# A Mamba block with a mixture of experts: expert tiles of two sizes, shared banks, and a router moved ahead of the scans

## The diff under test

The expert tiles get two sizes: 31 of 256 slots and 9 of 128, interleaved in a fixed order, with an expert's last odd 128 slots in a short tile; the router computes the places for this. The two halves of an expert's down product, and of the MLP's second product, go to one PSUM bank and are read by one instruction. The router's transposes and scores stand in the prologue, the top two are found by two maxima instead of pairwise comparisons, and scatters are spread at 1.5 steps each. Of the last block's products fewer are added by GpSimd and more accumulated by TensorE. For the last three of eight output blocks VectorE weights the gathered rows by the gates, in place of products with diagonal matrices. VectorE puts some other work between a scan and its product. The decays are still written to PSUM. The diff, cut:

```diff
-TILES = (2 * BATCH * SEQ + NE * (SLOTS - 1)) // SLOTS
-ZTILES = TILES + 1
+UNITS = 2 * BATCH * SEQ // P + NE - 1
+PAIRS = (UNITS - NE) // 2
+TILES = UNITS - PAIRS
...
-GROUPS = [((1,) * NS,) * 2] + [((4,) * 4,) * 2] * (NB - 2) + [((4,) * 4, (2,) * 8)]
+GROUPS = [((1,) * NS,) * 2] + [((4,) * 4,) * 2] * (NB - 2) + [((4,) * 3 + (1,) * 4, (2,) * 2 + (1,) * 12)]
...
+FIRST = """A.LOADX A.XR A.TR0 A.TR1 R.TX00 R.TX01 L.L1 L.L2 L.L3 A.IN0 A.IN1 L.L4 L.L5 L.L6 L.L7 L.ROOT L.ZERO
+ A.CV0a A.CV0b A.CV0c A.TH0 A.IN2 A.CV1a A.CV1b A.CV1c A.TH1 A.IN3 A.SL0 R.LG0 A.CV2a A.CV2b A.CV2c A.TH2 A.SL1
+ A.CV3a A.CV3b A.CV3c A.TH3 A.SL2 A.SL3 L.XN A.XD A.BOUT A.DT0 A.DT1 A.DT2 A.DT3 R.TX10 R.TX11 R.LG1 A.SPE A.SPL
+ R.TX20 R.TX21 R.LG2 R.TX30 R.TX31 R.LG3 A.DTA0 A.DTU0 A.DTA1 A.DTU1 R.TX40 R.TX41 R.LG4 R.TX50 R.TX51
+ R.LG5 R.TX60 R.TX61 R.LG6 R.TX70 R.TX71 R.LG7"""
-R_STEP, R_AT = 1, 10
-M_WORK = ["UP0", "UP1", "UP2", "UP3", "MT", "DN0", "DN1", "NEXT"]
-M_FROM, M_TO = 52, NK - 38
-D_STEPS = [{"GA": M_TO + 2 + 8 * g, "MX": M_TO + 11 + 8 * g} for g in range(5)] + [
-    {"GA": NK + 2, "MX": NK + 16}, {"GA": NK + 10, "MX": NK + 36}, {"GA": NK + 16, "MX": NK + 48, "FI": NK + 52}]
+R_AT = 5
+M_ORDER = sorted(range(TILES), key=lambda i: (i + 0.5) / PAIRS if i < PAIRS else (i - PAIRS + 0.5) / (TILES - PAIRS))
+def size(i):
+    return 2 if M_ORDER[i] < PAIRS else 1
+def m_work(i):
+    return ["UP%d" % u for u in range(2 * size(i))] + ["MT"] + ["DN%d" % r for r in range(size(i))] + ["NEXT"]
+M_FROM, M_TO = 62, NK - 38
+D_VECTOR = 5
+D_STEPS = [{"GA": M_TO + 1 + 7 * g, "MX": M_TO + 11 + 7 * g} for g in range(5)] + [
+    {"GA": NK + 2, "MX": NK + 16}, {"GA": NK + 10, "MX": NK + 36}, {"GA": NK + 16, "MX": NK + 54, "FI": NK + 59}]
+VECTOR_WORK = ("RO", "CV", "SL", "YE", "Z0", "Z1", "Z2", "Z3", "OU", "RC", "M1", "AD", "FI")
+BETWEEN = ("CV", "YE", "OU", "M2")
...
     for t in range(AT):
-        out[R_AT + 9 + t].append(("R", "SC%d" % t, None))
+        out[R_AT + 9 + t * 3 // 2].append(("R", "SC%d" % t, None))
...
@@ TensorE: up products of a tile, then its down products in one bank
-                        for r in range(2):
-                            hc = 2 * pair + r
-                            last = products(dst[:, r * SLOTS:(r + 1) * SLOTS], lambda k: w1v[:, k, hc * P:hc * P + P],
-                                            lambda k: xsT[:, k, :], KC)
+                        for j in range(BT // cols):
+                            hc = int(name[2]) * (BT // cols) + j
+                            last = products(dst[:, j * cols:(j + 1) * cols], lambda k: w1v[:, k, hc * P:hc * P + P],
+                                            lambda k: xsT[:, k, 0:cols], KC)
...
+                    last = products(bank(key)[:, r * DM:r * DM + DM], lambda k: hid[:, 0, k, r:size(i) * P:size(i)],
+                                    lambda k: w2[:, k, :], HC)
+                    if r == size(i) - 1:
+                        last.then_inc(*is_full(key))
...
@@ VectorE: the top two
-                    nc.vector.tensor_tensor(c4, other, this, ALU.is_gt)
-                    step(nc.vector.tensor_tensor(t4, other, this, ALU.is_equal))
-                    step(nc.vector.tensor_tensor(t3, t3, eb, ALU.mult))
...
-                    step(nc.vector.tensor_tensor(cmp, cmp, tie, ALU.add))
-                    step(nc.vector.tensor_reduce(rank, cmp.rearrange("p (t f) -> p t f", f=NE), AX_X, ALU.add))
...
+                    step(nc.vector.tensor_reduce(best, by_te(left), AX_X, ALU.max))
+                    step(nc.vector.tensor_tensor(by_te(mask), by_te(left), over_e(best), ALU.is_equal))
+                    step(nc.vector.tensor_tensor(mask, mask, place, ALU.mult))
+                    step(nc.vector.tensor_reduce(red, by_te(mask), AX_X, ALU.max))
+                    step(nc.vector.tensor_tensor(by_te(mask), by_te(place), over_e(red), ALU.is_equal))
...
@@ VectorE: the product of a scan is owed, and given before or after the next piece of other work
+            def do(kind, name, i):
+                if kind == "S":
+                    chore(kind, name, i)
+                elif kind == "L" or name[:2] in VECTOR_WORK or name in ("M201", "M211"):
+                    if name[:2] not in BETWEEN:
+                        product()
+                    chore(kind, name, i)
+                    product()
...
@@ VectorE: the last three combinations
+                elif kind == "D" and name[:2] == "AD":
...
+                            nc.vector.scalar_tensor_tensor(out=dst, in0=gy[b][:, k, t, :],
+                                                           scalar=gates[:, k, i * NT + t:i * NT + t + 1], in1=dst,
+                                                           op0=ALU.mult, op1=ALU.add).then_inc(d_add, 1)
```

More of the change, by code:

```diff
@@ L153, in events @@
         out[at["GA"]].append(("D", "GA", g))
+        for i in range(2 * NT):
+            out[at["GA"] + (i * 7 // 8 if g < 5 else 0)].append(("D", "G%d" % i, g))
         out[max(at["GA"], D_STEPS[g - 2]["MX"] + 3) if g >= 2 else at["GA"]].append(("D", "LD", g))
@@ L159, in events @@
         out[fi + 1].append(("D", "ST", g))
-    work = [(w, t) for t in range(TILES) for w in M_WORK]
+    work = [(w, t) for t in range(TILES) for w in m_work(t)]
     other = [sum(cost(kind, name) for kind, name, i in slot) for slot in out]
@@ L180, in steps @@
     later = LATER.get(engine, {})
-    return [(k, e) for k, q, e in sorted((k + later.get(kind, 0), q, (kind, name, i))
+    return [(k, e) for k, q, e in sorted((k + later.get(name[:2] if kind == "C" else kind, later.get(kind, 0)), q, (kind, name, i))
                                          for q, (k, kind, name, i) in enumerate(EVENTS))]
@@ L186, in program @@
     return [e for k, e in steps(engine)]
-PROLOGUE = [("A", name, 0) for name in FIRST_A]
+PROLOGUE = [(kind, name, 0 if kind == "A" else None) for kind, name in (e.split(".") for e in FIRST.split())]
 def reader(kind, name, i):
@@ L195, in reader @@
         return "dve", (kind, "SL" + name[2], i)
+    if kind == "C" and name[:2] == "M2":
+        return "dve", (kind, "M2%s1" % name[2], i)
     if kind == "C" and name[:2] != "T1":
         return "dve", (kind, name, i)
+    if kind == "M" and name == "DN0":
+        return "act", (kind, "DN%d" % (size(i) - 1), i)
     if kind == "R" and name in ("LG", "BL"):
@@ L224, in bank_uses @@
             take(key)
-        elif kind == "C" and name[:2] in ("Z0", "Z1", "Z2", "Z3", "OU", "T1", "M1", "M2"):
+        elif kind == "C" and name[:2] in ("Z0", "Z1", "Z2", "Z3", "OU", "T1", "M1", "M2") and key[1] not in ("M201", "M211"):
             take(key)
@@ L235, in bank_uses @@
             take(("M", "START", 1))
-        elif kind == "M" and name != "NEXT" and key != ("M", "MT", TILES - 1):
+        elif kind == "M" and name not in ("NEXT", "DN1") and key != ("M", "MT", TILES - 1):
             take(key)
@@ L322, in mamba_moe @@
         x1_flat = x1[:, :, :].rearrange("p t d -> p (t d)")
-        EARLY, GATEB, RED, CNT, COUNTS, NTILE, ENDS, BASE, STEPS, TI, EF = 0, 64, 72, 104, 112, 240, 248, 256, 264, 280, 328
-        earlier = x1_flat[:, EARLY:EARLY + NE * NE]
+        GATEB, RED, STEPS, TI, EF, EO, ECMP, PLACE, SMALL = 64, 72, 104, 136, 176, 216, 256, 576, 832
+        place = x1_flat[:, PLACE:PLACE + AT * NE]
         gateb = x1_flat[:, GATEB:GATEB + NE]
         red = x1_flat[:, RED:RED + AT]
[L327 to L334, removed]
+        n_units, n_pairs, n_odd, pair_end, odd_end, odd_off, pair_more, limit = (
+            x1_flat[:, SMALL + i * NE:SMALL + i * NE + NE] for i in range(8))
+        odd_from = x1_flat[:, SMALL + 8 * NE:SMALL + 8 * NE + 1]
+        steps = x1_flat[:, STEPS:STEPS + AT]
+        ti = x1_flat[:, TI:TI + TILES]
+        ef = x1_flat[:, EF:EF + TILES]
+        eo = x1_flat[:, EO:EO + TILES]
+        ecmp = x1_flat[:, ECMP:ECMP + TILES * NE]
         zeros = xc[:, 1, 0:2, :].rearrange("p c t -> p (c t)")
@@ L619, in _ @@
             nc.gpsimd.memset(zeros, 0.0).then_inc(consts, 1)
-            iota(steps, [[SLOTS, 16]])
-            iota(ti, [[1, ZTILES]])
+            iota(steps, [[P, AT]])
+            iota(ti[:, 0:PAIRS], [[2, PAIRS]])
+            iota(ti[:, PAIRS:TILES], [[1, TILES - PAIRS]], base=2 * PAIRS)
+            iota(place, [[0, AT], [-1, NE]], base=NE)
             nc.gpsimd.memset(halo[:, :, :, :], 0.0).then_inc(consts, 1)
@@ L649, in do @@
                     form(i // 2 + 2)
-                elif kind == "A" and name == "HKEEP" and i == 0:
+                elif kind == "L" and name == "ZERO":
                     pool.wait_ge(x_in[NB - 1], 16)
-                    for z in range(ZTILES * SLOTS // ZROWS):
+                    for z in range(Z_ROWS // ZROWS):
                         pool.dma_start(slot_x[z * ZROWS:(z + 1) * ZROWS, :].rearrange("(p t) d -> p (t d)", p=P),
@@ L679, in do @@
                         pool.wait_ge(routed, 2)
-                        pool.wait_ge(zero_out, 16 * (ZTILES * SLOTS // ZROWS))
```

(83 more changed lines are left out.)

307 lines of the change are left out of this document (156 added, 151 removed), and 8 rows, old and new, of tables (STEPS_A, STEPS_C).

## The program it belongs to

```python
x = L0_attn_x                                   # (2, 2048, 256)
xn = layernorm(x)                               # no weights
# s: Mamba mixer and MLP on rmsnorm, both with residual
h  = rmsnorm(xn)
xp, z = split(h @ in_proj_w.T)                  # 512 + 512 channels
xc = silu(conv4(xp) + conv_b)                   # causal, 4 taps
x_dbl = xc @ x_proj_w.T                         # 16 + 16 + 16 columns
dt = softplus(x_dbl[..., :16] @ dt_proj_w.T + dt_proj_b)
# per channel and each of 16 states:  h = h * exp(dt * A) + dt * xc * B;  y = sum over states of h * C
y = (y + xc * D) * silu(z)
s = xn + y @ out_proj_w.T
s = s + silu(rmsnorm(s) @ mlp_w1.T) @ mlp_w2.T
# g: top 2 of 8 experts, relu MLP 256 -> 1024 -> 256, weighted by softmax values
g = silu(sum over 2 of top value * (relu(xn @ w1[e] + b1[e]) @ w2[e] + b2[e]))
out = x + s * g
```

## Where the time went without the edit

| | |
|---|---|
| time, median of 3 runs | 1687.63 us (1685.59 to 1691.13) |
| the profiled execution's own time | 1688.73 us |
| its span | 1686.9 us |
| TensorE busy | 1376.1 us (82%) |
| VectorE busy | 1270.1 us (75%) |
| GpSimd busy | 1191.7 us (71%) |
| ScalarE busy | 909.1 us (54%) |
| mean granted TensorE clock | 0.904 |
| DMA | 301.46 MB, 179 GB/s |

### One profiled run, no edit

How to read it: one execution, slowest core, us unless ns; L and a number is a source line. 1 busy time by engine, 2 the same in 40 slices (tenths; PEclk the granted TensorE clock), 3 DMA queues, 4 the chain that set the end, 5 groups by cost and what they waited for, 6 DMA issues and landing times.

```text
span 1686.9 us, 17807 instructions
## 1 busy us (share of the span) xinstructions
PE 1376.1 (82%) x5328; PEld 1000.2 (59%) x5328; DVE 1270.1 (75%) x1545; ACT 909.1 (54%) x1967; POOL 1191.7 (71%) x619
## 2 busy tenths in 40 slices
PE   3565272988989898989899898899997989778677
PEld 1442022766677666766687666676776668645355
DVE  7469762887977897879778987889788968768522
ACT  3532333565575656665757565755756465535441
POOL 3523885775798679767797779767986798787830
PEclk9577775999999899989999999999999999879789
DMA  8713443754377436753486437544764447455530
GB/s 315 288 44 112 165 144 142 244 179 154 125 248 241 150 119 202 258 178 125 159 283 200 158 127 262 182 167 133 244 245 148 170 162 273 153 162 178 174 110 25
DMA packets 124321, 301.46 MB, mean 179 GB/s; under 512 B 14376, under 2 KB 26800, under 8 KB 113984
## 3 DMA queue, kind: packets, MB, share of 16 engines
q1 hardware_dynamic: 109200, 262.28, 45.8%
q0 software_dynamic: 9024, 27.27, 4.7%
q10 hardware_dynamic: 6000, 10.75, 1.9%
HBM read 258.57 MB, written 41.68 MB: 178 GB/s over the span
## 4 chain that ended last, share of the span: by engine, by line
PE 48%; DVE 13%; POOL 11%; ACT 9%; issue 9%; DMA 1%; DVEq 0%; SPq 0%; ACTq 0%; POOLq 0%
PE prod L909 38%; DVE state L1238 7%; PE ysum L961 5%; POOL dbu L644 4%; POOL slot_x L631 3%; POOL hxc L660 2%; ACT state L719 2%; DVE prod L1263 1%; DVE hxc L1249 1%; PE prod L914 1%; POOL late L691 1%; PE prod L1082 1%; ACT late L880 1%; PE prod L949 1%; DVE late L1309 1%
## 5 line engine op out<-in xcount | busy, mean ns | idle before, releaser
L1238 DVE TENSOR_TENSOR_SCAN state<-state,carry,dbu 128x512 f32<-128x512 f32 x512 | 657.8, 1285 | 218.6 <-ACT state L719 171.4
L644 POOL TENSOR_TENSOR dbu<-dtu,bb 128x1024 f32<-128x1024 f32 x256 | 602.5, 2360 | 81.5 <-DVE state L1238 76.4
L660 POOL TENSOR_TENSOR hxc<-hxc 128x1024 f32<-128x1024 f32 x164 | 386.6, 2357 | 246.9 <-DVE hxc L1249 246.8
L719 ACT ACTIVATE state<-dt,par 128x512 f32<-128x512 f32 x512 | 353.5, 692 | 106.2 <-DVE hxc L1249 91.0
L1249 DVE TENSOR_TENSOR hxc<-state,cb 128x512 f32<-128x512 f32 x512 | 354.3, 692 | 44.7 <-DVE state L1238 2.4
L909 PE MATMUL prod<-late 128*128 128x256 f32 x1248 | 302.6, 401 | 42.2 <-issue 15.6
L909 PEld LDWEIGHTS prod<-late 128*128 128x128 f32 x1248 | 256.5, 208 | 86.0 <-issue 46.3
L909 PE MATMUL prod<-xsT,late 128*128 128x256 f32 x1248 | 292.0, 386 | 9.7 <-DVE xc L1273 5.9
L909 PEld LDWEIGHTS prod<-xsT,late 128*128 128x128 f32 x1248 | 239.9, 194 | 65.9 <-issue 21.9
L961 PE MATMUL ysum<-hxc,ident 128*128 128x512 f32 x368 | 200.4, 673 | 84.0 <-POOL hxc L660 30.4
L717 ACT COPY carry<-state 128x1 f32<-128x1 f32 x384 | 61.3, 160 | 235.6 <-DVE hxc L1249 228.6
(11 more groups left out here) (152 smaller groups left out, 1263.2 us busy)
## 6 DMA issues: line engine op xcount, KB each, us to landing
bb<-bc_rows SPq DMA_DIRECT2D x256, 256.0 KB, 5.6
cb<-bc_rows SPq DMA_DIRECT2D x256, 256.0 KB, 4.1
late<-moe SPq DMA_DIRECT2D x39, 1028.0 KB, 4.9
late<-moe SPq DMA_DIRECT2D x39, 1024.0 KB, 5.3
slot_x<-xc POOLq DMA_DIRECT2D x20, 512.0 KB, 11.7
xs<-slot_x SPq DMA_DIRECT2D x39, 256.0 KB, 5.7
slot_y<-ys ACTq DMA_DIRECT2D x39, 256.0 KB, 3.5
late<-x SPq DMA_DIRECT2D x12, 512.0 KB, 8.6
```

What stands on the lines that cost most here:

```text
L644: nc.gpsimd.tensor_tensor(dbu[:, v % 3, :, :], dtu[:, n % 2, 2 * h:2 * h + 2, :], b, ALU.mult).then_inc(dbu_ready, 1)
L660: nc.gpsimd.tensor_tensor(hxc[:, to, :, :], hxc[:, to, :, :], hxc[:, piece, :, :], ALU.add).then_inc(summed, 1)
L719: nc.scalar.activation(state[:, k % 2, :], dt[:, n % 2, 2 * h + k % 2, :], ACT.Exp, scale=par[:, P_ALOG + col(k):P_ALOG + col(k) + 1]).the ...
L1238: nc.vector.tensor_tensor_scan(state[:, c, :], state[:, c, :], dbu[:, v % 3, c, :], carry[:, n % 2, col(k):col(k) + 1], ALU.mult, ALU.add) ...
```

## A guess before measuring

The prediction took TensorE, busy 177 of 200 us, to bound the long middle. From 1687.6 us it took 28 (expert work), 4 (shared banks), 12 (last block's additions) and 8 (combinations): 1635 us, between 1605 and 1664.

## On the chip

Run time went down by 3.8%.

The changed kernel takes 1624.27 us (1619.38 to 1628.02, four runs) against 1689.11 us for the kernel before in the same runs: 0.9617 of its time, 95% interval 0.9595 to 0.9638, or 64.8 us less. The profiled execution has a span of 1617.5 us.

The account below looks back on a forecast made before the run.

Parts of the forecast that it names:

- the largest term of the sum: Expert layer in the long middle: less TensorE work for nine half-size tiles, counted as 28 us less.
- What leaves TensorE there shortens the span: Long middle: TensorE, 177 of 200 us busy, bounds it; work removed shortens the span until VectorE, about 10 us behind, takes over.
- The saving itself: Expert products on TensorE: 594.6 us falls to 563, 32 us less, with a short tile's up half at 6.2 us.
- The shared banks, 4 us in the sum: Shared PSUM banks save some hand-overs on ScalarE and VectorE, worth 4 us.
- The end: End of the kernel: GpSimd's work is on the chain; fewer additions gain 12 us, combinations moved to VectorE 8 us.
- the groups: Last block: nine GpSimd additions fewer, 21 us, against nine more TensorE accumulations: 12 us gained.
- the combinations: End of the kernel: three of eight combinations leave TensorE for an idle VectorE, 8 us gained.
- the discount from 21 to 12 us: Last block: GpSimd loses 21 us of additions, but TensorE gets nine more accumulations, so only 12 us counted.
- The start counts nothing: Start: wide comparisons go, but transposes precede ScalarE's first decay and scatters spread over 48 steps; counted as nothing.
- the slower case: First scan waits some 25 us, short tiles stall, VectorE's scans hold the middle: about 1720 us; slower had chance 0.06.
- The short tiles stall on weights, 9 times 3 us: Expert tiles, part of the slower case: short tiles' weights have half the time to land, 9 times 3 us.

## Looking back

### Why the prediction was right in its number and wrong in its reasons

The forecast was 1635 us and the kernel took 1624.27 us. But the largest term of the sum, 28 us for TensorE's shorter expert work, was worth nothing, and the largest part that was found, 20 us from the convolution's steps, was not in the sum at all. That the two came out so near each other was luck.

**The main cause that the runs show** lies with the in-order engines around TensorE, not with the amount of TensorE's expert work: when the convolution's pieces come on VectorE, what GpSimd has to add in the last block, and who forms the last combinations. With the convolution's old steps put back (the three taps in one step, the tanh and the SiLU product sooner behind them), and nothing else, the kernel took 1644.64 us, 20.4 us more; with the last block's nine additions put back on GpSimd it took 1643.15 us, 18.9 us more; with the last three combinations put back on TensorE 1630.45 us, 6.2 us more. That is 45.5 of the 64.8 us, each part put back alone; these three together, with tile size, router and product order put back as well, gave 42.5 us.

**"What leaves TensorE there shortens the span" failed.** TensorE was busy for 177 of 200 us and I took that for a bound. With all tiles of 256 slots again it was busy for 1376.5 us instead of 1332.7, and the kernel took 1617.45 us, not more. The work taken off came back as idle time: 114 us of 1100 in the expert stretch, against 69 us of 1090.

Summed from the two timelines by what stands behind the wait, that is 42.5 us against 14.5 ahead of the experts' down products, 17.9 against 12.7 ahead of the tiles' transposes, and 16.5 against 8.5 ahead of the up products. So most of the new waiting is for ScalarE: 42.2 of the 42.5 us end within 0.2 us of its read-out of the tile's up products, and 27.8 of the 42.5 stand ahead of tiles of 256 slots. One of them at a short tile, in the changed kernel (from ScalarE's timeline and TensorE's: start, duration, instructions):

```profile
881.61 1.28 ACT L835 ACT_TABLE_LOAD   x1
...
883.27 1.28 ACT L743 ACT_TABLE_LOAD   x1
...
885.19 1.12 ACT L901 ACTIVATE late<-prod,late 128x128 f32<-128x128 f32 x4
...
886.41 5.31 PE L935 MATMUL prod<-late 128*128 128x256 f32 x16 [5.58 <-issue]
```

The tile's weights had landed at 871.9 us; what came last was ScalarE's read-out. Loads are the smaller part: 14.0 us of TensorE's waits stand ahead of the transposes that follow a short tile's up products, and all of them are for rows, which are asked for behind weights. A short tile halves the products but needs the same 2 MB of weights. With its rows asked for ahead of the weights, the wait for rows (17.9 us in all) became a wait for weights (17.1 us) and the kernel took 1626.88 us. Why ScalarE reads out so much later with the short tiles isn't shown.

**The stalls cost a second time, in the clock.** In the changed kernel TensorE stood idle for 5.33 us at 529 us, ahead of down products whose input ScalarE had not yet read out. Busy time in that stretch and the two after it (columns: start:end, length, PE, PEld, DVE, ACT, POOL, granted clock, DMA share, GB/s), then TensorE's timeline (start, duration, instructions):

```profile
529.46:534.79 5.33, 0.00 (x0) 0.03 (x1) 4.27 (x7) 5.27 (x13) 2.40 (x2) 0.99 0.00 0
534.79:540.00 5.21, 5.21 (x17) 4.32 (x18) 4.10 (x6) 3.99 (x10) 3.93 (x2) 0.68 0.63 225
540.00:545.00 5.00, 5.00 (x23) 3.79 (x22) 4.51 (x6) 3.53 (x9) 4.06 (x3) 1.00 0.89 289
```

```profile
534.79 5.33 PE L935 MATMUL prod<-late 128*128 128x256 f32 x16 [5.33 <-issue]
...
542.12 3.62 PE L935 MATMUL prod<-late 128*128 128x256 f32 x16
```

After the idle stretch the granted clock is 0.68, a mean of the two levels 1.2 and 2.4 GHz, and 16 records (8 products) take 5.33 us; 5 us later it is 1.00, and 16 take 3.62 us. The tile has 256 slots, so such stalls aren't the short tiles' alone. The Trainium skill ("TensorE: Matmul & The Clock Gate", What's actually happening) states that the engine's clock is gated down to 1.2 GHz after idleness; by that rule stalls lengthen the products behind them, and the trace agrees. Over the whole run a record of a down product costs 282.7 / 1136 = 0.249 us with short tiles and 290.3 / 1248 = 0.233 us without.

**The saving itself was mis-sized, without consequence.** I took 6.2 us for a short tile's up half, as if its weight loads bound it, and 32 us for the whole saving; measured are 594.6 - 550.8 = 43.8 us. By form of the product in the changed kernel:

```profile
L935 PE MATMUL prod<-xsT,late 128*128 128x256 f32 x992 | 233.6, 388 | 15.7 <-issue 6.9 <-DVE xc L1336 6.7 <-DVE xc L1354 1.5
...
L935 PE MATMUL prod<-xsT,late 128*128 128x128 f32 x288 | 34.5, 275 | 1.3 <-ACT x1T L845 1.3
```

The 32 records of a short tile's up half take 32 x 34.5 / 288 = 3.8 us, half of 32 x 233.6 / 992 = 7.5 us. A load's record lasts 0.194 us, yet the products' records follow each other every 0.120 us: the loads overlap. The Trainium skill ("TensorE: Matmul & The Clock Gate", Step-by-step: what each phase is for) states that weight loads can be pulled ahead of matmuls in flight; the spacing here agrees.

**The shared banks, 4 us in the sum, gave nothing:** with a bank each the kernel took 1621.74 us.

**The end was right in kind.** For the groups I had 12 us and 18.9 were measured, for the combinations 8 us against 6.2. The nine additions are 20.4 us of GpSimd, and with them the last block's scans took 18.4 us longer (202.1 against 183.7). The step that the sum had right is that GpSimd stands on the chain there: TensorE waited 20.6 us for GpSimd's additions in that block before, not at all after, and 17.3 us with them put back, 15.1 us of it at once. What it had wrong is the discount from 21 to 12 us: nearly all of their price came back.

**"The start counts nothing" held.** The first scan came 29.9 us later, as feared for the slower case, and with the router back among the scans the kernel took 1627.27 us, within the spread.

**The slower case named half of the flaw.** "The short tiles stall on weights, 9 times 3 us" would be 27 us. TensorE's waits at the short tiles are 28.8 us, but only the 14.0 us for rows behind the weights come from loads; the other 14.8 us, ahead of short tiles' down products, end with ScalarE's read-out. A term for such waits belonged into the sum, where it would have cancelled the one for TensorE.

**What is missing is the convolution.** In lines that the diff above doesn't show, the change spread its taps over three steps and put the SiLU product four steps behind the first instead of two. TensorE's wait for that product in the expert stretch fell from 43.1 to 7.0 us, and was 30.9 us with the old steps. Products that don't read it wait for it too (12.6 us ahead of the experts' down products with the old steps), since it frees one of the shared banks. Of the 20 us about half is idle time of TensorE and half is busy time at a lower clock (0.94 against 0.96 in the stretch). The row of waits was there to read before; I went by busy shares.

**What stays open:** with tile size, convolution, groups, combinations, router and product order all put back the kernel took 1666.75 us, still 21.7 us under the kernel before in the same runs, 11.2 us of it by the end of the experts and 8.8 us after the last scan. The joined x_proj product, the top two by maxima, the third buffer of decays' input with its later GpSimd work, the gathers dealt out one by one instead of eight at once, and the shifted steps were not tried alone; separate banks were, and gave nothing on top of the other changes.

### What to carry to other kernels

An engine that is busy for 89% of the time need not be the bound when the rest is waits on in-order neighbours: before counting a saving on it, read what it waits for and ask whether the saving shortens that wait or only lengthens it. A smaller tile halves the products but not the loads, so price it with the load it must still cover. Look for the piece of work that releases a shared buffer, and move that: here the convolution's pieces, dealt out over more steps, were worth 20 us, and 44 us of TensorE's work nothing.

### What the runs showed of the hardware

In four of the seven blocks in the expert stretch of the changed kernel, a wait of TensorE ahead of down products (6.0, 5.3, 4.6 and 5.6 us) was made by ScalarE: in the 5.33 us above ScalarE was busy for 5.27 us, with a block's squares and two table loads of 1.28 us each (for the root, and back to the exponential) ahead of the read-out that TensorE needed. And 128-column products ran at half the time of 256-column ones (0.120 against 0.235 us for a record), though each record has a weight load of its own that lasts 0.194 us.
